# Rotary halves without a swap matmul, the first head searched by folded keys in the tail of the projection stage, experts counted in two matmuls

## The diff under test

1. Query and key columns are permuted outside the kernel, so that the first halves of all heads lie in one block of 128 columns and the second halves in the next. The swap matmul and its PSUM banks go. VectorE makes both products straight from PSUM, with the bias, in four buffers each; the sum of a block then takes its own cosine product and the other block's sine product. GpSimd no longer makes a product. The scale of queries and keys is put into the cosine and sine tables by ScalarE; the tables hold 2048 positions for each of the two scales and serve both batches.
2. The V bias is not added to V but taken through the output matrix into the output bias; ScalarE copies V and the gate scores out of PSUM.
3. Folded keys are also made for the upper 1024 keys of batch 0 (12 blocks are folded, 8 before), and loaded to the upper row half of the folded stack.
4. EARLY goes from 1 to 18: 18 tiles of the search (the whole first head and two tiles of the second) run in the tail of stage A, each with four matmuls on both row halves into two PSUM pairs of 1024 columns, one absolute value on ScalarE and one fused add and maximum on VectorE. Stage B searches three tiles before its slots, and makes the shift of the first head at its start.
5. The expert counts come from two matmuls, with the running sums over tiles made on GpSimd.

```diff
-EARLY = 1
+AHEAD = 2
+EARLY = KT + AHEAD

+                nc.scalar.copy(v_sb[:, bass.ds(n, 1), :].rearrange("p a d -> p (a d)"), v_ps[s % 2][:, 0:D])
+                nc.scalar.copy(gate[:, n, :], v_ps[s % 2][:, D:VN]).then_inc(v_done, 1)
...
-                nc.scalar.activation(qk_sb[s % 2][:], qk_ps[s % 2][:], ACT.Identity, bias=bqk[:, m:m + 1],
-                                     scale=qk_scale[:, m:m + 1]).then_inc(qk_done, 1)
+                own = slice(G * GROUP, (G + 1) * GROUP)
+                for a in range(2):
+                    for table in (cos_sb, sin_sb):
+                        last = nc.scalar.activation(table[:, a, own], table[:, 1, own], ACT.Copy, scale=qk_scale[:, a * KD:a * KD + 1])
...
+            for qt in range(EARLY):
+                act.wait_ge(pair_mm, 2 * qt + 1)
+                if qt >= 2:
+                    act.wait_ge(near_read, qt - 1)
+                nc.scalar.activation(far[qt % 2], pair_ps[2 * qt % 3][:], ACT.Abs).then_inc(far_read, 1)
...
-                nc.gpsimd.tensor_tensor(qcos[s % 2][:], qk_sb[s % 2][:], cos_sb[:, bass.ds(G * GROUP, GROUP)],
-                                        ALU.mult).then_inc(qcos_done, 1)
...
+                nc.vector.scalar_tensor_tensor(qcos[m][:], qk_ps[m][:], bqk_raw[:, m:m + 1], cos_sb[:, m // KD, own],
+                                               ALU.add, ALU.mult).then_inc(qcos_done, 1)
+                nc.vector.scalar_tensor_tensor(qsin[m][:], qk_ps[m][:], bqk_raw[:, m:m + 1], sin_sb[:, m // KD, own],
+                                               ALU.add, ALU.mult).then_inc(qsin_done, 1)
...
-                nc.vector.tensor_tensor(qsin[s % 2][:], sw_ps[s % 2][:], sin_sb[:, bass.ds(G * GROUP, GROUP)],
-                                        ALU.mult).then_inc(qsin_done, 1)
-                nc.vector.tensor_tensor(roped[s % 2][:], qcos[s % 2][:], qsin[s % 2][:], ALU.add).then_inc(roped_done, 1)
+                other, sign = (m + 1, ALU.subtract) if m % 2 == 0 else (m - 1, ALU.add)
+                nc.vector.tensor_tensor(qcos[m][:], qcos[m][:], qsin[other][:], sign).then_inc(roped_done, 1)
...
+            def first_search(qt):
+                dve.wait_ge(pair_mm, 2 * qt + 2)
+                dve.wait_ge(far_read, qt + 1)
+                if qt >= 2:
+                    dve.wait_ge(near_read, qt - 1)
+                nc.vector.tensor_tensor_reduce(near[qt % 2], pair_ps[(2 * qt + 1) % 3][:], far[qt % 2], 0.5, LOWEST, ALU.add, ALU.max,
+                                               chunk_max[qt // KT][:, qt % KT, QC - 1:QC]).then_inc(near_read, 1)
...
-                nc.tensor.matmul(sw_ps[s % 2][:], swap_sb[:], qk_sb[s % 2][:], start=True, stop=True).then_inc(swap_mm, 1)
...
+            def first_search(k):
+                qt, sums = divmod(k, 2)
+                n = qt // KT
+                if k >= 3:
+                    before_k = k - 3
+                    if before_k % 2:
+                        pe.wait_ge(near_read, before_k // 2 + 1)
+                    else:
+                        pe.wait_ge(far_read, before_k // 2 + 1)
+                at = slice(0, QCOLS) if sums else slice(QCOLS, 2 * QCOLS)
+                for half in range(2):
+                    row = slice(half * HALF, half * HALF + RS)
+                    last = nc.tensor.matmul(pair_ps[k % 3][:, half * QCOLS:(half + 1) * QCOLS],
+                                            q_st[n][row, qt % KT * P:(qt % KT + 1) * P], f_st[n][row, at], start=True, stop=True)
+                last.then_inc(pair_mm, 1)
...
+            for qt in range(EARLY):
+                if qt % KT == 0:
+                    pe.wait_ge(stack_in[qt // KT], 16 * LOADS)
+                    pe.wait_ge(high_in[qt // KT], 16 * len(PAIRS))
+                for sums in range(2):
+                    first_search(2 * qt + sums)
+                if qt == 7:
+                    pe.wait_ge(routed, 1)
+                    nc.tensor.matmul(xt_ps[0][:, 0:TILES * T], before[:], onehot[:, 0:TILES, :], start=True, stop=True).then_inc(placed_mm, 1)
+                    nc.tensor.matmul(xt_ps[0][:, TILES * T:2 * TILES * T], ones[:], onehot[:, 0:TILES, :], start=True,
+                                     stop=True).then_inc(placed_mm, 1)
```

More of the change, by code:

```diff
@@ L83, in build_tables @@
     cos, sin = np.cos(angles), np.sin(angles)
-    heads = P // DH
-    rope = np.stack([np.tile(np.concatenate([cos, cos]), (heads, 1)),
-                     np.tile(np.concatenate([-sin, sin]), (heads, 1))]).astype(np.float32)
+    rope = np.stack([np.tile(cos, (H, 1)), np.tile(sin, (H, 1))]).astype(np.float32)
     ident = np.eye(P, dtype=np.float32)
[L89 to L92, removed]
     rank = np.arange(T, 0, -1, dtype=np.float32)[None, :]
@@ L138, in routed_attention_kernel @@
         ident_h = keep("ident_h", [P, P], F16)
-        stage_a(nc, x, w_qkv, b_qkv, w_out, b_out, sigs_t, bqk_cols, rope, ident, swap, rank, dispatch, token_id,
-                units, own_head, parts_dram, fold_dram, xn_dram, v_sb, onehot, ident_sb, ident_h, wout_sb, bout_row, dispatch_sb,
-                id_sb, q_st, k_st, f_st, stack_in, vh, shift, ones, before, chunk_max, exp_scale)
+        counts = keep("counts", [P, (TILES + 1) * T])
+        stage_a(nc, x, w_qkv, b_qkv, w_out, b_out, sigs_t, wqk_cols, bqk_cols, bv_cols, rope, ident, rank, dispatch, token_id,
+                units, own_head, parts_dram, fold_dram, fold2_dram, xn_dram, v_sb, onehot, ident_sb, ident_h, wout_sb, bout_row, dispatch_sb,
+                id_sb, q_st, k_st, f_st, stack_in, vh, shift, ones, before, chunk_max, exp_scale, counts)
         ffn_sb = v_sb
@@ L163, in folded, with load_stacks, rows @@
     return qt % 4 != 0
-def load_stacks(sp, parts_dram, fold_dram, q_st, k_st, f_st, signal, row, b):
+def load_stacks(sp, parts_dram, fold_dram, q_st, k_st, f_st, signal, h, b):
+    def rows(dram, a, which, h, cols):
+        return dram[a, which * D:(which + 1) * D].rearrange("(e h d) n -> e h d n", e=2, h=H)[:, h, :, cols]
     for first in (0, HALF):
@@ L170, in load_stacks, with load_high_folds @@
             to = slice(first + r * DH, first + (r + 1) * DH)
-            sp.dma_start(q_st[to, :], parts_dram[qa, bass.ds(row, DH), b * L:(b + 1) * L]).then_inc(signal, 16)
-            sp.dma_start(k_st[to, :], parts_dram[ka, bass.ds(row + D, DH), b * L:(b + 1) * L]).then_inc(signal, 16)
+            own = slice(b * L, (b + 1) * L)
+            sp.dma_start(q_st[to, :], rows(parts_dram, qa, 0, h, own)).then_inc(signal, 16)
+            sp.dma_start(k_st[to, :], rows(parts_dram, ka, 1, h, own)).then_inc(signal, 16)
             if first == 0:
-                sp.dma_start(f_st[to, :], fold_dram[ka, bass.ds(row, DH), b]).then_inc(signal, 16)
+                sp.dma_start(f_st[to, :], rows(fold_dram[:, :, b], ka, 0, h, slice(0, 2 * QCOLS))).then_inc(signal, 16)
+def load_high_folds(sp, fold2_dram, f_st, signal, h):
+    for r, (_, ka) in enumerate(PAIRS):
+        of = fold2_dram[ka].rearrange("(e h d) n -> e h d n", e=2, h=H)[:, h]
+        sp.dma_start(f_st[HALF + r * DH:HALF + (r + 1) * DH, :], of).then_inc(signal, 16)
 def take_rden(dve, nc, slot, u, den, rden, o_moved, rden_done, rden_out):
@@ L290, in stage_a @@
         first = sb("first", [P, TILES])
[L291 to L294, removed]
+        bv_col = sb("bv_col", [P, KD])
+        bv_wide = sb("bv_wide", [P, KD, P])
+        qcos = [sb(f"qcos{i}", [P, GROUP]) for i in range(MB)]
+        qsin = [sb(f"qsin{i}", [P, GROUP]) for i in range(MB)]
         parts = [sb(f"parts{i}", [P, PARTS, MB, GROUP], F16) for i in range(2)]
@@ L298, in stage_a @@
         fold_parts = [sb(f"fold_parts{i}", [P, PARTS, KD, 2, GROUP // 2], F16) for i in range(2)]
[L300 to L303, removed]
+        pair_ps = [ctx.enter_context(nc.psum_tensor(f"pair_ps{k}", [P, 2 * GROUP], F32)) for k in range(4)]
+        xt_ps = [pair_ps[3][:, k * GROUP:(k + 1) * GROUP] for k in range(KD)]
+        qk_ps = [pair_ps[k // 2][:, k % 2 * GROUP:(k % 2 + 1) * GROUP] for k in range(MB)]
+        v_ps = [pair_ps[2][:, k * GROUP:(k + 1) * GROUP] for k in range(2)]
+        far = [xt_sb[k][:].rearrange("p k n -> p (k n)") for k in range(2)]
+        near = [qsin[k][:].bitcast(BF16) for k in range(2)]
+        prefix = [sb(f"prefix{i}", [P, TILES + 1, T]) for i in range(2)]
+        placed = sb("placed", [P, TILES, T])
         norm_in = sem("norm_in")
@@ L310, in stage_a @@
         more_tables_in = sem("more_tables_in")
-        early_mm = sem("early_mm")
-        early_read = sem("early_read")
+        high_in = [sem(f"high_in{n}") for n in range(2)]
+        pair_mm = sem("pair_mm")
+        far_read = sem("far_read")
+        near_read = sem("near_read")
+        routed = sem("routed")
+        placed_mm = sem("placed_mm")
+        placed_done = sem("placed_done")
+        prefix_step = sem("prefix_step")
         weigh_done = sem("weigh_done")
@@ L329, in stage_a @@
         qk_mm = sem("qk_mm")
-        qk_done = sem("qk_done")
```

(105 more changed lines are left out.)

212 lines of the change are left out of this document (95 added, 117 removed).

## The computation

```python
def apply_rope(t):                      # t: B, H, L, 16
    t1, t2 = t[..., :8], t[..., 8:]
    return concatenate([t1 * cos - t2 * sin, t1 * sin + t2 * cos], axis=-1)

xn = layernorm(x)                       # x: 2, 2048, 256
q, k, v = split(xn @ w_qkv + b_qkv)     # 16 heads each
w = softmax(einsum('bhqd,bhkd->bhqk', apply_rope(q), apply_rope(k) / 4))
attn = einsum('bhqk,bhkd->bhqd', w, v) @ w_out + b_out
idx = argmax(xn @ sign(tile_sigs).T)    # one of 8 experts for each token
ffn = (xn @ W[idx] + b[idx])
out = x + attn + ffn
```

## Baseline

| what | value |
|---|---|
| median of 3 runs | 1536.85 us (1535.1 to 1539.82) |
| profiled execution, own time / span | 1537.77 / 1536.0 us |
| PE, DVE, ACT, POOL busy share | 94%, 81%, 83%, 24% |
| first projection matmul, last projection of queries and keys | about 15.7 us, about 136 us |
| last rotary sum of stage A (L691) | 141.07 to 142.4 us |
| routing on VectorE (L662 to L671) | 142.32 to 145.4 us |
| one tile of the first search in stage A (L770) | 145.40 to 148.07 us |
| first exponential input (st_ps, L1423) | 202.11 us |

### Its profile

How to read it: one execution, slowest core, us unless ns; L and a number is a source line. 1 busy time by engine, 2 the same in 40 slices (tenths; PEclk the granted TensorE clock), 3 DMA queues, 4 the chain that set the end, 5 groups by cost and what they waited for, 6 DMA issues and landing times. The chain is left out here.

```text
span 1536.0 us, 39431 instructions
## 1 busy us (share of the span) xinstructions
PE 1443.9 (94%) x13111; PEld 469.8 (31%) x13111; DVE 1241.6 (81%) x2687; ACT 1269.0 (83%) x1574; POOL 370.8 (24%) x429
## 2 busy tenths in 40 slices
PE   6997999999999899989999899989999999999999
PEld 3553222222222222222222222222222322222226
DVE  5777888888888788878888788878887888888803
ACT  4553169999999899989999799989998999988991
POOL 5986026200110021100110031001110211004661
PEclk9998579999999999999999999999999999999999
DMA  6535201411322112211221132222221132114443
GB/s 221 178 124 159 58 2 20 96 46 46 67 67 49 38 48 59 56 44 53 61 68 46 48 67 67 49 51 50 54 60 31 53 67 63 36 32 125 63 71 117
DMA packets 86151, 104.16 MB, mean 68 GB/s; under 512 B 30853, under 2 KB 69397, under 8 KB 85154
## 3 DMA queue, kind: packets, MB, share of 16 engines
q1 hardware_dynamic: 67616, 67.93, 17.2%
q0 software_dynamic: 13584, 29.44, 8.6%
q10 hardware_dynamic: 4722, 3.90, 0.9%
HBM read 71.93 MB, written 24.42 MB: 63 GB/s over the span
## 5 line engine op out<-in xcount | busy, mean ns | idle before, releaser
L1199 ACT ACTIVATE probs<-st_ps 128x1024 f32<-128x1024 f32 x1024 | 1017.8, 1038 | 30.2 <-PE st_ps L1423 14.3
L1226 DVE TENSOR_REDUCE chunk_max<-wide_ps 128x1 f32<-128x512 f32 x1276 | 847.2, 685 | 176.7 <-PE wide_ps L1409 165.7
L1438 PE MATMUL o_ps<-probs,vh 128*32 128x256 f32 x8192 | 662.2, 395 | 35.2 <-issue 17.5
L1423 PE MATMUL st_ps<-q_st,k_st 51*128 51x512 f16 x2048 | 639.9, 386 | 0.0
L1409 PE MATMUL wide_ps<-k_st,q_st 48*128 48x512 f16 x1276 | 466.4, 395 | 10.4 <-DVE chunk_max L1226 4.6
L1165 ACT ACTIVATE apart_abs<-wide_ps 128x512 f32<-128x512 f32 x384 | 232.9, 606 | 130.1 <-PE wide_ps L1409 106.9
L1409 PE MATMUL wide_ps<-f_st,q_st 48*128 48x512 f16 x768 | 303.0, 396 | 8.8 <-DVE chunk_max L1226 6.9
L1438 PEld LDWEIGHTS o_ps<-probs,vh 128*32 128x32 f32 x8192 | 162.0, 108 | 390.7 <-issue 332.7
L1232 DVE CUSTOM_DVE_ANT_0 fold_sum<-wide_ps,apart_abs 128x512 bf16<-128x512 f32 x384 | 261.3, 681 | 5.4 <-PE wide_ps L1409 3.2
L1409 PEld LDWEIGHTS wide_ps<-k_st,q_st 48*128 48x128 f16 x1276 | 115.4, 93 | 324.6 <-issue 201.8
L1103 POOL COPY vh<-v_sb 128x256 f32<-128x256 f32 x32 | 12.6, 398 | 800.1 <-ACT o_acc L1185 797.0
(11 more groups left out here) (140 smaller groups left out, 774.1 us busy)
## 6 DMA issues: line engine op xcount, KB each, us to landing
q_st<-qk_parts SPq DMA_DIRECT2D x192, 64.0 KB, 2.7
k_st<-qk_parts SPq DMA_DIRECT2D x192, 64.0 KB, 2.7
qk_parts<-parts SPq DMA_DIRECT2D x16, 512.0 KB, 2.9
ffn_sorted<-y_tile SPq DMA_DIRECT2D x40, 128.0 KB, 2.0
xn<-xn_sb SPq DMA_DIRECT2D x8, 512.0 KB, 4.0
o_t<-o_acc SPq DMA_DIRECT2D x128, 32.0 KB
rden_t<-rden SPq DMA_DIRECT2D x32, 128.0 KB, 2.6
v_sb<-in_L_attn_x_dram SPq DMA_DIRECT2D x4, 1024.0 KB, 9.3
```

Source lines behind the costliest of these rows:

```text
L1199: nc.scalar.activation(probs[kt % P_BUFS][:, half * (L // 2):(half + 1) * (L // 2)], st_ps[half][:], ACT.Exp, scale=scale).then_inc(exp_do ...
L1226: nc.vector.tensor_reduce(maxima[:, qt, j:j + 1], wide_ps[k % WIDE][:], AX_X, ALU.max).then_inc(wide_read, 1)
L1423: mm = nc.tensor.matmul(st_ps[half][:, c * 512:(c + 1) * 512].rearrange("p (c q) -> p c q", c=2), k_st[u][HALF:HALF + RA, kt * P:(kt + 1) ...
L1438: last = nc.tensor.matmul(o_ps[VW * c:VW * (c + 1), half * OQ:(half + 1) * OQ], vh[u][:, kt, :], probs[kt % P_BUFS][:, q:q + OQ], start=(k ...
```

## On the chip

The edit hardly moved the run time (+0.31%).

| | median | ratio to before, 95% interval |
|---|---|---|
| before | 1539.34 us (20 runs) | |
| after | 1542.56 us (20 runs) | 1.0031 [1.0017, 1.0044] |

A forecast was written before the change was run, and what follows sets the result against it. VectorE was to replace TensorE as stage A's bound (15 us earlier); with the faster search, first scores move from 202 to about 172. The rest unchanged: 1537 - 30 = 1507 us, range 1494 to 1521.

The forecast's parts named there:

- 15 from the search: Tail of stage A: 18 search tiles by operations of 1024 columns run faster than the old tiles, 15 us gained.
- all after that is the same work: From the first scores to the kernel's end nothing changes, so the 30 us won before stay: 1537 - 30 = 1507.
- VectorE becomes the bound; the stage ends about 15 us earlier: Stage A without the swap matmul: VectorE replaces TensorE as bound; end near 122 us, 15 us earlier, not 27.
- the 3.1 us a step: VectorE per stage A step: two products of 0.69 us, a sum of 0.69 to 1.17, statistics about 0.6.
- 18 tiles with routing and counting: Tail of stage A: 33 us for 18 tiles at 3.7 us for two, plus 4 us; ends near 160.
- Three old tiles, the shift and its DMA: After the tail, before the first scores: about 11 us, so first scores move from 202 to about 172.
- an early fall of the clock: First 100 us: less dense matmuls drop the clock to 0.50, 60 us more over the steps, about 1580; held unlikely.
- a late return of the clock in slot 0: First head: the clock returns late, costing up to 15 us; called a smaller risk.

## Afterwards

### Why the prediction was wrong

The forecast was 1507 us from 1537: 15 us from stage A, 15 from the search, and the same work after that. The sign, the range and the size were wrong; the measured ratio is 1.0031 [1.0017, 1.0044].

- **Main cause: new stack loads that kept only as much as two DMA engines of 16 busy.** Putting the first and second halves of all heads apart made every load of a head two runs of 8 rows, and the copy has 2 as its outermost dimension. While such loads ran, the DMA share was 0.13 and the rate 50 GB/s; where a load took 16 neighbouring rows (of mixed heads, the same amount of work) they were 0.51 and 124 GB/s. The Trainium skill, page DMA: Bandwidth & Descriptors, section on why a DMA increments its semaphore by 16, says that such a copy goes over the largest number of engines up to 16 that divides the slowest dimension of both sides. Two engines are 0.125 of 16, and the trace agrees. With the same rows walked as eight pairs, and nothing else changed, the kernel took 1521.92 us, 0.9876 [0.9834, 0.9919] of before, where the changed kernel stands at 1.0031.
- **How that became time.** What SyncE issued behind loads landed late. The zeroing of the id table took 13.7 us to land, so GpSimd's scatter of the ids began at 214.08 (at 201.63 where the zeroing stood ahead of the loads), the ids came back 23.6 us after slot 0 (before: 13.7), and SyncE, which works in order, could not move slot 0's results: 8.4 us of wait. The store of the softmax reciprocals, behind the loads of slot 4, took 12.3 us (before: 5.5), and the shift of slot 2 waits for it on SyncE: 10.3 us of wait on TensorE (before: 1.8). After these pauses TensorE's granted clock was 0.50 (261:266 and 283:287), and the means of 240:280 and 280:320 are 0.87 and 0.83 (with the ids off this queue 1.00 in 240:320). Slot 1 took 59.7 us and not 39.1. With the ids read back by GpSimd the kernel took 1521.05 us (0.9863): SyncE then did not stand, and the loads of slot 4 had gone out 7 us before the store, so both waits went. With only the ids made earlier, by the zeroing ahead of the loads, it took 1535.67 us (0.9966), because the second wait stayed. A third, smaller wait lay before the slots: ScalarE waited 6.5 us for a store of query and key parts that SyncE had issued behind loads, and its first operation of the search began 3.8 us later than with either other order of rows.
- **The step that cost most: "all after that is the same work".** The work was the same; the landing times in one in-order queue were not. The forecast had counted the loads at the old landing time and did not look at what stood behind them. This step was put at nothing and lost 20.6 us in slot 1.
- **"VectorE becomes the bound; the stage ends about 15 us earlier" failed too.** The last rotary sum ended at 142.4 in both kernels, the last projection at 136.0 before and 135.4 after. The busy times were forecast well (products 0.74 us, not 0.69; sums 0.93, within 0.69 to 1.17), but the 3.1 us a step is the upper end of the forecast's own sum (2.7 to 3.15), and within a group the projections came every 2.6 us. A group of 512 tokens nevertheless took 14.7 us late in the stage where four such steps and the transposes make about 11.5. The sum by busy time leaves out the chain between groups: VectorE's products wait for GpSimd, the mean of the next group stands behind them, then ScalarE normalises, TensorE transposes, ScalarE copies, and TensorE stands 1.4 and 1.5 us. With the mean moved ahead of the products alone, the last rotary sum ended 13.4 us earlier and the kernel took 1533.09 us, 0.9955 [0.9937, 0.9972]. Against 1.0031 that is 12 us. Two of the early groups took 17.3 us: four scalings of the rotary tables (2.5 us of ScalarE, new with the change) stand there between the normalising and the cast that GpSimd waits for, 4.8 us and not 2.4 as later in the stage. This is read from the timeline; no run takes it away.
- **The search was nearly right.** The forecast put 37 to 38 us on 18 tiles with routing and counting. It took 34.4 us from the last rotary sum (142.4 to 176.8) and 41.4 from the last projection, and the forecast's start, near 122, is 15 us before the old last projection. One operation on 1024 columns took 1.02 us on ScalarE and 1.22 on VectorE, against 1.05 and 1.3. Three old tiles, the shift and its DMA were put at 11 us and took 11.1. From the last rotary sum to the first scores it was 45.5 us instead of 59.7: 14.2 us won, where 15 were forecast.
- **The rival named, an early fall of the clock, did not come.** In 22:138 the mean granted clock was 0.97 with TensorE busy 80% of the time, less than the 90% on which the forecast had rested its doubt. The fear of a late return of the clock in slot 0 did not come true either: slot 0 took 44.3 us from first scores to end, before 44.4.

With both losses taken away (ids by GpSimd, mean first) the kernel took 1508.6 us, 0.9798 [0.9766, 0.983] of before, 2 us from the forecast. That nearness is in part luck: the first scores came 26.0 us earlier and not 30, and slots 0 and 1, which the forecast left unchanged, were 2.1 us shorter. But gains of the named kind exist, and the change as made did not collect them.

### What to carry to other kernels

When a change permutes a layout, read the loads of it as new instructions: look at the outermost dimension of each copy, and at what the issuing queue sends or waits for behind them; a small store late in an in-order queue can hold a whole slot. When work leaves the engine that bounded a pipelined stage, add up the chain that hands one group to the next, not only busy times, and put the operation that starts that chain ahead of the ones that wait. An engine queue that may stand for a slow result (here the ids of a scatter of 32 pieces) is the wrong place for anything that a slot needs.

### What the runs showed of the hardware

- Loads of 64 KB as [2, 8] rows of 4 KB moved at some 50 GB/s with a DMA share of 0.13; as [8, 2] the same rows went at 83 GB/s and 0.31, and 16 neighbouring rows at 124 GB/s and 0.51. An issue on SyncE took 0.42 us for neighbouring rows, 0.59 for [2, 8] and 0.65 for [8, 2]. The kernel with the order that was dearest to issue stood at 0.9876 of before, that with [2, 8] at 1.0031.
- Small copies on the same queue (20 KB and 8 KB) took 13.7 and 12.3 us to land behind the [2, 8] loads, 2.4 and 2.3 us behind [8, 2], 2.4 and 5.9 us behind neighbouring rows, and 2.1 and 5.5 us in the kernel before. The cost is in standing right behind [2, 8] loads: issued 7 us after the last of them, the 8 KB store took under 4 us.
- After TensorE had stood for 8 and 10 us its clock was at 0.50 again, and a matmul of 512 columns took 0.61 us instead of 0.39. The two waits add up to 18.7 us and slot 1 was 20.6 us longer; that the clock makes the difference is likely but was not measured apart.
